# A graph kernel on Trainium2: the order of ScalarE's and VectorE's work while the edge lists are prepared

### Which function is being tuned?

```python
def gin(h, eps, wa, ba, wb, bb):
    agg = segment_sum(h[src], dst, num_segments=n)
    return relu(((1 + eps) * h + agg) @ wa + ba) @ wb + bb

h = relu(gin(x, eps1, w1a, b1a, w1b, b1b))
x = layernorm(x + log_softmax(gin(h, eps2, w2a, b2a, w2b, b2b)))
W_rel = (w_comp @ V).reshape(90, 16, 16)
e = concat([x[src] @ Ws.T, edge_attr @ Ws.T, x[dst] @ Ws.T], 1) @ Wa.T
msg = einsum('ei,eio->eo', x[src], W_rel[etype]) * e
out = layernorm(x + segment_sum(msg, dst, n))
```

### What does the change do?

ScalarE waits for one memset of VectorE and makes a copy of two columns into `st1`, a tile that is overwritten later, between its third and fourth transfer. The two loads of `eps` and the four of `bias` are issued from inside the loop over the transposed groups, after the second group's copy and after the copies of the first destinations. The two copies of the small operands (`ws_rep`, `wa_rep`), with the wait for all 19 weight loads ahead of them, come after the fourth group's copy. VectorE casts the sources after its test of the destinations in place of before it, and casts the types right behind them in place of behind the key tables.

```diff
--- before.py
+++ after.py
@@ -656,38 +656,39 @@
             act.dma_start(ident[:, :], ident_c).then_inc(s_check, 16)
             act.dma_start(check, check_c).then_inc(s_check, 16)
             act.dma_start(bound, bound_c).then_inc(s_check, 16)
+            act.wait_ge(s_wl, 1)
+            nc.scalar.copy(st1[:, 0:2], w_next[:, 0, 0:2])
             act.dma_start(ws_sb[:, :], ws).then_inc(s_w, 16)
             act.dma_start(wa_sb[:, :], wa.rearrange("a (k o) -> (a o) k", k=3),
                           allow_slow_non_contiguous=True).then_inc(s_w, 16)
             act.dma_start(comp_sb, w_comp).then_inc(s_w, 16)
             act.dma_start(v_sb, weight.rearrange("b i o -> (b i o)").rearrange(
                 "(i b o) -> b i o", i=F, b=BASES)).then_inc(s_w, 16)
-            for k, a in enumerate((eps1, eps2)):
-                act.dma_start(eps[:, k:k + 1], a.partition_broadcast(P)).then_inc(s_w, 16)
-            for k, a in enumerate((b1a, b1b, b2a, b2b)):
-                act.dma_start(bias[:, k, :], a.partition_broadcast(P)).then_inc(s_w, 16)
             for k, a in enumerate((w1a, w1b, w2a, w2b)):
                 act.dma_start(w_lin[:, k, :], a).then_inc(s_w, 16)
             act.dma_start(spread_sel, spread_c).then_inc(s_w, 16)
             for k, a in enumerate((b1a, b1b, b2a, b2b)):
                 act.dma_start(b_lin[:, k:k + 1], a.rearrange("(o a) -> o a", a=1)).then_inc(s_w, 16)
 
-
             act.wait_ge(s_check, 16 * 3)
-            act.wait_ge(s_w, 16 * 19)
-            nc.scalar.copy(ws_rep, ws_sb[:, :].rearrange("o (a i) -> o a i", a=1).broadcast_to([F, SLOTS, F]))
-            nc.scalar.copy(wa_rep, wa_sb[:, :].rearrange("o (k a) -> o k a", a=1).broadcast_to([F, 3, P])).then_inc(s_rep, 1)
             into = {DST: dst_t, SRC: src_idx, TYPE: type_t[:, :]}
             for g, (k, at, width) in enumerate(EDGE_T):
                 act.wait_ge(s_tr, g + 1)
                 nc.scalar.copy(into[k][:, at:at + width], PS[g % 2][:, 0:width]).then_inc(s_tc, 1)
                 if g == 1:
+                    for k, a in enumerate((eps1, eps2)):
+                        act.dma_start(eps[:, k:k + 1], a.partition_broadcast(P)).then_inc(s_w, 16)
                     act.wait_ge(s_first, 1)
                     nc.scalar.copy(firsts, PS[4][:, 0:TILES_A // 2]).then_inc(s_firstc, 1)
                     act.wait_ge(s_firstc, 1)
                     nc.scalar.copy(first[0:1, :, 0:CW], firsts[0:1, 0:WINDOWS].rearrange(
                         "a (n w) -> a n w", w=CW)).then_inc(s_firstc, 1)
+                    for k, a in enumerate((b1a, b1b, b2a, b2b)):
+                        act.dma_start(bias[:, k, :], a.partition_broadcast(P)).then_inc(s_w, 16)
                 if g == 3:
+                    act.wait_ge(s_w, 16 * 19)
+                    nc.scalar.copy(ws_rep, ws_sb[:, :].rearrange("o (a i) -> o a i", a=1).broadcast_to([F, SLOTS, F]))
+                    nc.scalar.copy(wa_rep, wa_sb[:, :].rearrange("o (k a) -> o k a", a=1).broadcast_to([F, 3, P])).then_inc(s_rep, 1)
                     act.wait_ge(s_int, 1)
                     nc.scalar.copy(staged[:, :, 0:CA * GA], src_digits[:, 0, :].rearrange(
                         "p (n t) -> p n t", n=ACHUNKS)).then_inc(s_intc, 1)
@@ -948,8 +949,6 @@
             v.tensor_copy(raw3[DST], dst_i).then_inc(s_prep, 1)
             v.tensor_scalar(ends[:, 0, 0:EDGE_BLOCKS], dst_i[:, :, 0], float(NODES), None, ALU.min)
             v.tensor_scalar(ends[:, 1, 0:EDGE_BLOCKS], dst_i[:, :, P - 1], float(NODES), None, ALU.min).then_inc(s_ends, 1)
-            dve.wait_ge(s_e, 16 * 6)
-            v.tensor_copy(raw3[SRC], src_i).then_inc(s_prep, 1)
             dve.wait_ge(s_prep, 1)
             chain(v.tensor_tensor(steps[:, :, 0:P - 1], raw3[DST][:, :, 1:], raw3[DST][:, :, 0:P - 1], ALU.subtract))
             chain(v.tensor_reduce(worst[:, 0:1], steps[:, :, 0:P - 1], AX.XY, ALU.min))
@@ -970,6 +969,9 @@
             chain(v.tensor_tensor(slack, slack, bound, ALU.add))
             chain(v.tensor_reduce(worst[:, 1:2], slack, AX.XY, ALU.min))
             v.tensor_reduce(worst[:, 2:3], worst[:, 0:2], AX.X, ALU.min).then_inc(s_dmin, 1)
+            dve.wait_ge(s_e, 16 * 6)
+            v.tensor_copy(raw3[SRC], src_i).then_inc(s_prep, 1)
+            v.tensor_copy(raw3[TYPE], type_i).then_inc(s_row, 1)
 
             dve.wait_ge(s_firstc, 1)
             pair_first = firsts.rearrange("p (g q) -> p g q", q=2)
@@ -994,7 +996,6 @@
                                    scalar=float(NC), in1=by_tile[:, CA - 1:GROUPS - 1, GA - 1].rearrange(
                                        "p (n w) -> p n w", w=CA), op0=ALU.mult, op1=ALU.add).then_inc(s_staged, 1)
             v.tensor_scalar(src_digits[:, 2, :], src_idx[:, 0:TILES_A], LOW, None, ALU.arith_shift_right).then_inc(s_int, 1)
-            v.tensor_copy(raw3[TYPE], type_i).then_inc(s_row, 1)
             v.tensor_scalar(rem_i, src_i, KC * P - 1, None, ALU.bitwise_and).then_inc(s_rem, 1)
 
             dve.wait_ge(s_w, 16 * 19)
```

### Where does the old version spend its time?

One profiled execution on the slowest core, in us unless ns is written; L12 is line 12 of the kernel. 1 busy time (PEld: TensorE's weight loads), 2 busy tenths in 40 slices (PEclk: granted clock), 3 DMA queues, 4 the chain that ended last, 5 costly groups with the idle time before them and its releaser, 6 DMA issues.

```text
span 887.6 us, 27639 instructions
## 1 busy us (share of the span) xinstructions
PE 737.9 (83%) x9597; PEld 644.7 (73%) x9597; DVE 736.6 (83%) x1416; ACT 440.7 (50%) x1491; POOL 399.4 (45%) x380
## 2 busy tenths in 40 slices
PE   2366677677688328999999999999999999999993
PEld 2244444444433227999999999999999999999992
DVE  3899989999869819888898898899889889989941
ACT  2265666766623302355555555555555555555533
POOL 1300000000000377777767777776777777677200
PEclk9999999999989569999999999999999999999986
DMA  4000000000036120211111121121121111111100
GB/s 96 15 1 1 1 2 1 1 1 1 2 134 206 22 35 9 57 33 32 36 47 31 33 52 31 31 54 30 31 54 30 31 36 49 31 33 43 16 3 11
DMA packets 92037, 30.23 MB, mean 34 GB/s; under 512 B 77484, under 2 KB 86277, under 8 KB 91984
## 3 DMA queue, kind: packets, MB, share of 16 engines
q1 hardware_dynamic: 77800, 25.79, 11.2%
q0 software_dynamic: 11904, 3.26, 3.3%
q10 hardware_dynamic: 2280, 0.52, 0.3%
HBM read 28.76 MB, written 0.75 MB: 33 GB/s over the span
## 4 chain that ended last, share of the span: by engine, by line
PE 66%; DVE 21%; issue 5%; DMA 3%; ACT 2%; POOL 1%; ACTq 1%; DVEq 0%; SPq 0%; POOLq 0%
PE ps L1710 31%; PE ps L1730 23%; DVE window L1062 9%; PE ps L1740 4%; DVE window L1068 4%; PE ps L1544 4%; PE ps L1573 2%; DVE window L1098 2%; DVE window L1101 2%; POOL arena L638 1%; DMA arena<-x_tab,src_row 1%; PE ps L1775 1%; DVE window L1077 0%; DMA arena<-in_L_gnn_b2b 0%; DMA window<-in_edge_attr 0%
## 5 line engine op out<-in xcount | busy, mean ns | idle before, releaser
L638 POOL DMA_INDIRECT arena<-x_tab,src_row x372 | 389.3, 1047 | 407.5 <-DMA x_tab<-arena 270.7
L1710 PE MATMUL ps<-arena 128*128 128x119 bf16 x5208 | 322.8, 218 | 28.6 <-DVE arena L1391 20.0
L1710 PEld LDWEIGHTS ps<-arena 128*128 128x128 bf16 x5208 | 306.3, 99 | 37.4 <-DVE arena L1391 20.5
L1730 PE MATMUL ps<-arena 128*90 128x128 f32 (+1 forms) x1612 | 239.3, 291 | 0.0
L845 ACT COPY arena<-ps 90x384 f32<-90x384 f32 (+1 forms) x217 | 98.0, 451 | 223.0 <-PE ps L1730 215.9
L1730 PEld LDWEIGHTS ps<-arena 128*90 128x90 f32 x1612 | 191.6, 159 | 7.6 <-issue 7.6
L1544 PE MATMUL ps<-window 128*128 128x300 bf16 (+2 forms) x812 | 116.3, 287 | 61.0 <-DVE window L1068 60.7
L739 ACT CAST arena<-ps 128x500 f32 x203 | 121.4, 598 | 77.6 <-PE ps L1547 58.4
L1419 DVE TENSOR_TENSOR arena<-arena,ps 128x768 f32<-128x768 f32 (+1 forms) x124 | 136.6, 1122 | 1.1
L1062 DVE TENSOR_TENSOR window<-iota_hi,doubled 128x800 bf16<-128x800 f16 (+1 forms) x232 | 131.6, 627 | 0.3 <-PE ps L1547 0.3
L1544 PEld LDWEIGHTS ps<-window 128*128 128x128 bf16 x812 | 64.7, 100 | 92.0 <-DVE window L1068 71.5
(11 more groups left out here) (181 smaller groups left out, 396.8 us busy)
## 6 DMA issues: line engine op xcount, KB each, us to landing
arena<-rem_tab SPq DMA_DIRECT2D x31, 448.0 KB
arena<-b_tab SPq DMA_DIRECT2D x403, 6.0 KB
window<-in_edge_attr SPq DMA_DIRECT2D x12, 512.0 KB, 4.0
arena<-x_tab,src_row POOLq DMA_INDIRECT x372
arena<-in_dst SPq DMA_DIRECT2D x1, 384.0 KB
arena<-in_src SPq DMA_DIRECT2D x1, 384.0 KB
arena<-in_edge_type SPq DMA_DIRECT2D x1, 384.0 KB
arena<-const_check ACTq DMA_DIRECT2D x1, 320.0 KB, 4.1
```

The costliest lines, as they stand in the source:

```text
L638: pool.indirect_dma_start(x_rows[:, k, j, :], None, x2_tab, bass.IndirectOffsetOnAxis(ap=src_row[:, t:t + 1], axis=0),).then_inc(s_r3[k], 16)
L1710: last = mm(PS[b][:, q * FX * HC:(q + 1) * FX * HC], src_oh[:, k, i // 3, t * P:(t + 1) * P], x2_parts[:, i // 3, i % 3].rearrange("p f h ...
L1730: last = mm(PS[FILL_BANK[i]][0:RELS, at + d0 * F:at + d1 * F], type_f[:, k, G * j + q, :], outer[q][:, k, j, :], start=(q == 0), stop=(q = ...
```

### How fast was the old version?

| | before |
|---|---|
| device time, median of 3 | 892.34 us (891.32 to 893.25) |
| profiled execution | 889.62 us |
| its span | 887.6 us |
| PE busy | 737.9 us (83%) |
| DVE busy | 736.6 us (83%) |
| ACT busy | 440.7 us (50%) |
| POOL busy | 399.4 us (45%) |

### What was predicted before the run?

It took ScalarE's load wait and table load to hold the first 37 us, and VectorE to bound what follows the flag. 6.2 + 1.2 = 7.4 us off 892.3 gave 884.9; it predicted 885.0 us, range 882.8 to 888.0.

### What happened to the run time?

Change in run time: -0.76%.

| | before | changed |
|---|---|---|
| device time, median | 892.34 us (7 runs, 890.15 to 893.47) | 885.21 us (7 runs, 883.82 to 888.53) |
| ratio | | 0.9924, 95% interval 0.9908 to 0.9941 |
| profiled execution, its span | 889.62 us, 887.6 us | 886.39 us, 884.5 us |
| PE, DVE, ACT, POOL busy | 737.9, 736.6, 440.7, 399.4 us | 740.4, 737.0, 442.1, 399.9 us |
| flag written (VectorE, start) | 36.67 us | 29.93 us |

By the ratio the changed kernel is 6.8 us faster (5.3 to 8.2 us by the interval; the two medians lie 7.1 us apart), and the flag, behind which every engine branches, is written 6.74 us earlier. The predicted time was 885.0 us.

What follows compares the result with a forecast made beforehand.

Steps and rivals of the forecast that it cites:

- the sum of 7.4 us: Preparation up to the flag: 6.2 us from earlier key tables plus 1.2 us from the type cast leaving the chain.
- 6.2 us for the first key table: VectorE's key tables, before the flag: start near 13.8 in place of 20.0 us, 6.2 us earlier.
- 1.2 us for the type cast: VectorE behind the key tables: the type cast of 1.20 us has left the chain.
- 6 issues of 0.48 us: ScalarE's queue at the start: six issues of about 0.48 us each move behind the first copies.
- the queue free at 10.0 us: ScalarE: table load runs between issues, queue free at about 10.0 us, group copies start there, 6.8 us earlier.
- where 11.0 was predicted: TensorE's spread product for the first destinations: follows the group copies at 11.0 us and ends at 12.7.
- The prediction's strongest rival: Preparation: late bias loads delay small operands and flag, TensorE's clock drops longer mid-kernel; about 894 us; slower given 0.02.
- with 15.8 predicted: ScalarE after the first group copies: the four bias issues hold it until about 15.8 us.
- 19.6 was predicted: Late bias loads: land near 19.6 us, small products end near 23.5, before VectorE asks at about 26.
- slid as a whole: Everything after the flag: bound by VectorE (76.85 of 82 us), should slide as a whole, 892.3 to 884.9 us.

### Why was the prediction right?

The time came out at 885.21 us, against 885.0 us predicted; the sum of 7.4 us stands against 6.74 us at the flag. Its large term, 6.2 us for the first key table, was right for its reasons and measured 6.35. The small one, 1.2 us for the type cast, was not there: what came behind the key table was 0.39 us. That the median fell by 7.1 us, closer to 7.4 than the flag did, is within the scatter of the runs and no merit of the sum.

**The main cause.** The kernel before held the first copy of transposed edge numbers on ScalarE until the last of 19 small loads had landed, the function table was loaded and the small operands were copied, at 16.73 us, though TensorE's first transposes were done by 8.7. The change puts the copy at 8.92 us, the first destinations out at 13.1 in place of 20.0, and, since VectorE is through with its test and casts at 13.7, its key tables at 13.66 in place of 20.01. The flag is written at 29.93 in place of 36.67 us: 6.74 us, and the device time fell by 6.8 (5.3 to 8.2). With ScalarE's part of the change alone the flag came at 32.02 us and the kernel took 888.61 us; with VectorE's part alone 36.17 and 891.78 us, no measurable gain. The two are 4.65 and 0.50 us of lead alone and 6.74 together: with ScalarE's part alone VectorE's test waited for the sources (until 12.15 us) and ended only at 17.2, so ScalarE's earlier copies need the new order for their last 2.1 us. The new order alone has no first destinations to work on before 20 us.

**The wait that was moved did the work, not the loads.** The prediction charged 6 issues of 0.48 us to the chain. With all six issued in their old place, and the rest of the change in (the wait and the small copies late, the early copy, VectorE's new order), the flag came at 31.03 us and the kernel took 887.21 us: 5.64 of the 6.74 us remain. ScalarE's first group copy then began at 11.69 us, 0.1 us behind its last issue; in the kernel before, 3.4 us of waiting for the landing, 1.28 us of table load and 0.6 us of small copies lay between (11.32 to 16.73). Which of the three would have done without the others was not tried. The 2.8 us for which ScalarE's copies were held shrank to 1.1 us at the flag, because TensorE was busy with its neighbour products (the ones for VectorE's test) until about 10.8 us and VectorE with its test and casts until 13.7.

**The queue was free sooner than predicted, to no effect.** The prediction let the table load run "between issues" and had the queue free at 10.0 us. ScalarE loaded its table from 2.10 to 3.38 us while its sequencer issued loads at 2.17, 2.58 and 3.06, so the last of the 13 issues was over at 8.43 and the copies began at 8.92. TensorE started its product for the first destinations at 10.82, where 11.0 was predicted, but that nearness is luck: the prediction had TensorE wait for the copies, and they were done at 9.98; what it was busy with until then were its neighbour products, which the prediction doesn't name. Without the early copy, with the table load of 1.28 us in front of the group copies, the flag stood at 29.90 us; the load costs nothing there. The Trainium skill, "ScalarE: Activation LUTs", section "What ACT_TABLE_LOAD costs", measures about 1283 ns for one load, and about 1380 ns of drain with it at each switch to a different set. The trace agrees on the load, with 1.28 us each time; of the drain these first loads show nothing, for the next copy began 0.02 us behind them (3.40, and 16.14 before).

**The term that failed: 1.2 us for the type cast.** The sum counted the cast as gone from behind the key tables, since the chain that it read went from the cast through TensorE's transposes and small products. But VectorE's own work behind the cast ended at the same 33.74 us, and part of it waited for GpSimd: a gain on one way needs the same gain on the other. With VectorE's part alone the cast's absence brought 0.65 us from the key table to the flag (16.01 against 16.66 us). In the changed kernel it brought nothing: with the cast put back there, the flag came 22.84 us after the cast of the destinations, against 22.97 in the changed kernel. In its early place it delayed the first key table by 0.53 us (6.70 against 6.17 after the cast of the destinations), and taking it out of its late place mostly brought VectorE sooner to a wait for GpSimd. That was read from one execution. In the changed kernel the operation on two columns of `eps` took 1.85 us where it had taken 0.15, and ended when GpSimd's last table operation did (22.00 + 2.14 us); with the cast put back, the remainders in front of it took 2.31 us in place of 1.27 and `eps` 0.16.

**The 6.2 us of the first key table were close, but not carried in full.** The lead was 6.35 us when that table began (13.66 against 20.01) and 5.69 where VectorE takes the first digit of the sources (17.46 against 23.15), since now GpSimd's first operation was ahead of it: the table took 2.52 us in place of 1.00. With GpSimd held until it was done, it took 1.00 us again, and the flag moved by 0.1 us only. In these operations the engines wait for each other, and whoever goes second pays; swapping the order moved the wait and didn't remove it. The Trainium skill, "SBUF — State Buffer", section "SBUF: two separate sides", says that VectorE and GpSimd share a port pair as an exclusive lock, held for a whole instruction, with the other engine blocked, where VectorE's operation is in a mode with two ports, or has two inputs in SBUF and GpSimd's reads from it. The trace agrees for some operations: the same subtraction takes 1.00 or 2.52 us by who was first, and an operation of two columns 0.15 or 1.85 us. Others, as the two of 0.56 us at 17.46 and 17.95, ran beside a GpSimd operation (15.41 to 19.23) at no loss, and which of them take the lock was not tried. The lead then grew again to 6.63 where `ident_eps` starts (24.20 against 30.83) and was 6.74 at the flag.

**The late bias loads never mattered.** The prediction's strongest rival had them land several microseconds late and hold the small operands and the flag, with TensorE's clock dropping for longer in the middle stages, at about 894 us. The last one was issued at 14.43 us (the issues ended at 14.88, with 15.8 predicted) and had landed by 17.76 (19.6 was predicted), the small products were done at 21.8, and VectorE first asked for one at 27.04: 5.2 us to spare.

**What lies behind the branch.** It slid as a whole, as predicted, but the profiled pair shows that only in part. Starts in us, read from the timelines:

| profiled kernel | flag | first window operation | last window operation | first gather | span |
|---|---|---|---|---|---|
| before | 36.67 | 38.25 | 241.42 | 300.91 | 887.6 |
| changed | 29.93 | 31.52 | 236.66 | 298.97 | 884.5 |
| ScalarE's part alone | 32.02 | 33.62 | 240.61 | 300.60 | 887.1 |
| VectorE's part alone | 36.17 | 37.76 | 242.77 | 303.46 | 889.4 |
| six loads in their old place | 31.03 | 32.62 | 236.13 | 298.22 | 885.5 |
| no early copy | 29.90 | 31.49 | 236.60 | 297.26 | 883.3 |
| GpSimd held | 30.26 | 31.84 | 236.03 | 296.38 | 883.3 |
| types cast late | 30.20 | 31.79 | 236.09 | 295.83 | 882.5 |

From the first window operation to the end of the span are 849.4 us in the execution of before and 850.7 to 853.5 us in the seven others, whenever they start. So the execution of before that was profiled ran fast behind the branch (889.62 us with a median of 892.34) and that of the changed kernel somewhat slow (886.39 with 885.21), and their spans differ by only 3.1 us. The lead was 6.73 us at the first window operation, 4.76 at the last, 2.95 at the transposes of the edge logits (285.44 against 288.39) and 1.94 at the first gather.

Within the window stage the traces show where it went. TensorE's granted clock falls from 1.00 to 0.50 (1.2 of 2.4 GHz) for about 3.5 us at a time: three times in that stage before, four times in the changed kernel. One of the four, with no fall near it before, met a place where VectorE waits for TensorE (a stretch of 4 us and VectorE's next operation; stretch, length, busy PE, PEld, DVE, ACT, POOL, granted clock, DMA):

Before:

```profile
181.00:185.00 4.00, 3.07 (x25) 1.69 (x25) 3.65 (x6) 2.02 (x4) 0.00 (x0) 1.00 0.00 0
185.74 0.26 DVE L1077 TENSOR_TENSOR window<-iota_hi,doubled 128x182 bf16<-128x182 f16 x1 [1.09 <-PE ps L1547]
```

Changed:

```profile
174.00:178.00 4.00, 3.57 (x17) 1.80 (x18) 3.16 (x6) 1.20 (x2) 0.00 (x0) 0.57 0.00 0
179.81 0.26 DVE L1078 TENSOR_TENSOR window<-iota_hi,doubled 128x182 bf16<-128x182 f16 x1 [2.64 <-PE ps L1548]
```

VectorE waited 1.55 us longer there, and the lead fell from 7.48 us one group of windows earlier to 5.93. In the 4 us before the clock fell, TensorE was busy for 1.58. The eight profiled executions have three to six such falls in a window stage of 203.2 to 207.0 us, at places that differ from one to the next, so this is scatter between executions and no cost of the change as far as they tell; such a stretch cost nothing in the first 8 us of the stage in the kernel with the six loads in their old place, which ran at 0.50 with VectorE's operations at the same distances. What took the lead from 4.76 to 2.95 us was not followed up. Behind that TensorE paused for 3.47 us between two transposes, against 1.99 us in the execution before, for nothing that the profile shows.

The medians agree with the flags: 7.1 us of time for 6.74 us of lead, 4.1 for 4.65, 0.9 for 0.50, 5.5 for 5.64 and 6.7 for 6.77.

### What carries over to other kernels?

Where an in-order queue both loads operands and copies what the next engine waits for, look for the wait on the loads first: with the wait, and the copies that need it, put behind the copies that don't, 5.6 of the 6.7 us were there (with the table loaded early and VectorE's order changed) before a single load was issued later. Price each part of a preparation that runs over several engines by the flag or semaphore that ends it, since the parts here were worth 4.65 and 0.50 us alone and 6.74 together, and an operation taken off VectorE beside a busy GpSimd may only lengthen the next one. Where two ways meet, look at the end of both before pricing an operation on one: here they ended within 0.01 us of each other. Where the change is within the scatter of one execution, compare milestones in the traces and medians of several runs, not two spans.

### What did the runs show of the hardware that was not expected?

- In the changed kernel ScalarE's table load (2.10 to 3.38 us) and a copy (3.40) ran while its sequencer went on issuing transfers at its usual pace, one each 0.48 us.
- An operation of two columns on VectorE (`eps` plus one) took 0.15 us, and 1.85 us where GpSimd had begun an operation of 2.14 us 0.3 us earlier; both ended together. The busy time of VectorE hides such a wait, for it counts as part of the operation.
- The same key table took 1.00 us when it began 0.05 us ahead of GpSimd's operation and 2.52 us when it began 0.52 us behind; GpSimd's took 2.52 in the first case and 2.17 us in the second. With VectorE's work ahead of it half a microsecond shorter the order turned over (13.53 against GpSimd's 13.54), and the end of the stretch moved by 0.1 us.
